# A decoder layer on one core: the first expert's products and gelus issued ahead of the gate, and cross attention's end in another order

## The chip, the cores and the metric

The kernel runs on one core of a Trainium2 chip. The metric is the device time of one execution in microseconds (us); the lower the better. Of the kernel before there are three timed runs and one execution taken by the hardware profiler.

## What is computed

The input x has 4 batches of 512 rows of 128 values, in fp32. Three stages follow each other, each closed by a residual and a layer norm:

```python
x = layernorm(x + self_attention(x))            # 16 heads, relative positions
x = layernorm(x + cross_attention(x, ctx))      # 16 heads, 77 context rows
p = softmax(x @ Wg + bg)                        # gate over E = 8 experts
selected = p * mask_of_the_two_largest(p); selected /= selected.sum(-1) + 1e-8
h = gelu(einsum('bsf,efh->bseh', x, W1) + b1)   # 128 -> 512 for every expert
y = einsum('bseh,ehf->bsef', h, W2) + b2        # 512 -> 128
x = layernorm(x + ffn), with ffn = einsum('bsef,bse->bsf', y, selected)
```

Every expert is computed for every row; the gate only weights the eight results.

## The kernel before, in words

`decoder_kernel` calls `self_attention`, `cross_attention` and `experts` one after the other. The last two are each a block of their own: every engine has its instruction list written out by hand, engines wait for each other through semaphores only, and at the end of a block all engines wait until every one is through (line 787 is cross attention's block).

**Cross attention's end.** The inner loop works in units u of eight heads of 128 rows, eight units to a batch (`CU`). After the last unit of the last batch the three engines run what is left of it (`finish(B - 1, ...)`), mixed with the output projection: per batch b, TensorE transposes the attention result (`turn_at2`), ScalarE copies it (`at2_T`, L959), TensorE multiplies it by wo2 (`cross_out`), VectorE adds the residual and takes the statistics (`sums2`, L995 to L1004), ScalarE takes the root (`root2`, L964), VectorE inverts and normalises (`hat2`, L1009 and L1012), TensorE transposes the result (`turn_x2`), ScalarE copies it twice, as fp32 and rounded to fp32r (`x2_T`, L968 and L969), and VectorE forms the rest x - rounded x (`low2`, L1115). The last 128 rows of the last batch pass through `out_T` on ScalarE (L932), `turn_out` on TensorE (L1246) and `norm` on VectorE (L1080) first. Then `logits(b)` multiplies by the gate's weights (L1291, eight columns wide) and `first_hidden(ch)` (L1303) computes chunks 0 and 1 of the first expert's first product.

**The experts.** A step k is one batch of 512 rows for one expert; there are 32 of them, 8 for each pair of experts. The hidden layer has C = 4 chunks of 128. Every product is three fp32r matmuls of 512 columns (high x high, high x low, low x high), so a step is 4 x 3 matmuls for `hidden` (L1621) and 4 x 3 for `down` (L1640). For each chunk ScalarE applies gelu twice, giving `hf` in fp32 and `hh` in fp32r (L1470, L1474), and VectorE forms `hl` = hf - hh (L1525, `low_chunk`). `down(p, k, c)` waits for `gelu_low`, `hidden` of the next step for `gelu_high` of the same chunk, since it writes the same PSUM bank. `add` (L1548, L1552) weights a step's result by `share` and adds it up. TensorE's order in a `slot` is hidden(k, c), down(k - 1, c) for c = 0 to 3.

**The gate.** VectorE runs 25 short dependent steps (`link`, L1535 to L1717); between the third and the fourth ScalarE takes the exponential (L1459). After steps 14, 18, 21 and 24 (`MEANWHILE`) the chain makes room for one `low_chunk` of step 0. When all 25 are done, `turn_sel` (L1654, 32 matmuls) moves the weights across, ScalarE copies them (`selS`, L1484), and SP writes them to DRAM and reads them back, broadcast, as `share`. In TensorE's list `turn_sel` stands ahead of down(0, 0, 3):

```python
for c in range(2, C):
    hidden(0, 0, c)
...
for c in range(C):
    hidden(0, 1, c)
    if c == C - 1:
        turn_sel()
    down(0, 0, c)
```

Exponential, root and gelu are in different function tables of ScalarE, and each change loads a table (ACT_TABLE_LOAD).

## Time and profile before

| | us |
|---|---|
| three timed runs | 728.16, 728.41, 730.49 |
| their median | 728.41 |
| the profiled execution, whole | 725.53 |
| its span in the trace | 723.8 |
| TensorE busy | 665.4 (92%) |
| ScalarE busy | 563.5 (78%) |
| VectorE busy | 551.8 (76%) |
| GpSimd busy | 345.8 (48%) |
| mean granted TensorE clock | 0.973 of full speed |

All times in the trace count from the start of the span. Self attention ends at about 405 us, cross attention at 528.5, and the experts fill the rest. A busy TensorE is not TensorE at its peak, since the records of overlapping matmuls are joined; the spacing of starts tells its pace. A clock of 1.00 is 2.4 GHz and 0.50 is 1.2 GHz.

### The profile page before, as it was taken

The page shows a single profiled execution, that of the slowest core. Times are in us where ns is not written, and L with a number is a line of the kernel's source. Part 1 is how long each engine was busy: PE and PEld are TensorE (multiplying, and loading weights), DVE is VectorE, ACT ScalarE, POOL GpSimd, SP SyncE. Part 2 cuts the span into 40 slices and gives each one's busy share as a digit, 9 for nine tenths or more (in the row PEclk, how much of TensorE's full clock was granted, in tenths as well). Part 3 has the DMA queues.
Part 4 walks back from the last instruction along what each step waited for, and adds up shares of the span by engine and source line. Part 5 has one row for each costly group of instructions (what it writes and reads, how often), then busy time and mean ns, then how long its engine had stood idle before and what let it go on. Part 6 is the DMA issues. An engine that isn't in the chain of part 4 may idle for free. (4 is left out here: it accounts for less than half of the span.)

```text
span 723.8 us, 16269 instructions
## 1 busy us (share of the span) xinstructions
PE 665.4 (92%) x5628; PEld 494.1 (68%) x5628; DVE 551.8 (76%) x1351; ACT 563.5 (78%) x875; POOL 345.8 (48%) x344
## 2 busy tenths in 40 slices
PE   4889999999999999999998788999689999999993
PEld 1356666676666766667677546888668888888882
DVE  5667777778777787777887498886765887787877
ACT  3668778788887888878865578998478999999993
POOL 4537766777667776777778413225000332133300
PEclk9989999999999999999999999999869999999997
DMA  3799999999999999999992200000004122122101
GB/s 127 297 376 356 392 389 401 400 386 403 393 394 383 380 393 384 381 393 372 394 376 106 60 1 1 1 0 1 1 1 149 65 83 87 30 87 87 58 0 59
DMA packets 34433, 156.48 MB, mean 216 GB/s; under 512 B 5995, under 2 KB 12447, under 8 KB 16959
## 3 DMA queue, kind: packets, MB, share of 16 engines
q1 hardware_dynamic: 33503, 154.56, 56.2%
q10 hardware_dynamic: 864, 1.05, 0.5%
q8 instruction: 40, 0.66, 0.4%
q14 instruction: 26, 0.21, 0.1%
HBM read 83.04 MB, written 72.56 MB: 215 GB/s over the span
## 5 line engine op out<-in xcount | busy, mean ns | idle before, releaser
L305 POOL TENSOR_SCALAR neg<-neg,nmax 128x512 f32<-128x512 f32 x128 | 214.2, 1674 | 98.0 <-DVE nmax L471 95.0
L471 DVE CUSTOM_DVE_ANT_0 neg<-psum,bd 128x512 f32<-128x512 f32 x256 | 175.4, 689 | 78.3 <-PE psum L624 76.3
L370 ACT ACTIVATE staged<-psum 128x1024 f32<-128x1024 f32 x121 | 124.3, 1027 | 54.6 <-PE psum L610 48.4
L377 ACT ACTIVATE probT<-psum 128x512 f32<-128x512 f32 x256 | 149.8, 597 | 17.2 <-PE psum L632 15.2
L632 PE MATMUL psum<-ident,neg 128*128 128x128 f32 x1024 | 155.3, 274 | 2.5 <-POOL neg L305 2.1
L632 PEld LDWEIGHTS psum<-ident,neg 128*128 128x128 f32 x1024 | 126.6, 141 | 30.6 <-issue 8.0
L624 PE MATMUL psum<-ksz,qus 128*128 128x512 f32 x256 | 135.5, 529 | 0.0
L1525 DVE TENSOR_TENSOR hl<-hf,hh 128x512 fp32r<-128x512 f32 x128 | 93.8, 738 | 37.9 <-ACT hh L1474 35.3
L1470 ACT ACTIVATE hf<-psum,b 128x512 f32<-128x512 f32 x128 | 88.2, 689 | 12.5 <-PE psum L1621 5.5
L1474 ACT ACTIVATE hh<-psum,b 128x512 fp32r<-128x512 f32 x128 | 87.3, 682 | 0.0
L610 PE MATMUL psum<-pos,qvs 32*128 32x512 f32 x256 | 64.6, 509 | 17.3 <-issue 10.6
L624 PEld LDWEIGHTS psum<-ksz,qus 128*128 128x128 f32 x256 | 48.6, 190 | 37.2 <-issue 33.9
L648 PE MATMUL psum<-probT,vz 128*32 128x128 f32 x2048 | 69.2, 276 | 0.7 <-ACT probT L377 0.7
L477 DVE TENSOR_SCALAR neg<-neg,nmax 128x512 f32<-128x512 f32 x128 | 65.5, 512 | 0.0
L1369 POOL COPY b2e<-b 128x1 f32 (+1 forms) x8 | 3.9, 482 | 117.5 <-DVE part L1548 70.2
L648 PEld LDWEIGHTS psum<-probT,vz 128*32 128x32 f32 x2048 | 52.0, 109 | 11.5 <-issue 10.4
L610 PEld LDWEIGHTS psum<-pos,qvs 32*128 32x128 f32 x256 | 24.6, 189 | 47.2 <-issue 35.2
L361 ACT ACTIVATE hi<-psum,biasm,lom 128x512 fp32r<-128x512 f32 x48 | 37.3, 777 | 19.8 <-DVE qvs L450 12.2
L1621 PE MATMUL psum<-x2Th,w1h 128*128 128x512 f32 x126 | 50.3, 399 | 2.0 <-ACT hh L1474 1.6
L1640 PE MATMUL psum<-hh,w2h 128*128 128x512 f32 x128 | 50.8, 397 | 0.0
L1640 PE MATMUL psum<-hl,w2h 128*128 128x512 f32 x128 | 50.1, 392 | 0.0
L1640 PE MATMUL psum<-hh,w2l 128*128 128x512 f32 x128 | 50.1, 391 | 0.0
(169 smaller groups left out, 1080.5 us busy)
## 6 DMA issues: line engine op xcount, KB each, us to landing
bd_rows<-staged SPq DMA_DIRECT2D x64, 1026.0 KB, 6.8
bd<-bd_rows SPq DMA_DIRECT2D x64, 1024.0 KB, 10.0
share<-gate_rows SPq DMA_DIRECT2D x8, 1024.0 KB, 4.7
bd_rows<-staged SPq DMA_DIRECT2D x64, 64.1 KB, 7.6
w<-in_w SPq DMA_DIRECT2D x16, 256.0 KB, 3.0
out<-final SPq DMA_DIRECT2D x4, 256.0 KB, 2.2
wst<-in_wst SPq DMA_DIRECT2D x1, 520.0 KB, 6.8
xr<-in_x SPq DMA_DIRECT2D x2, 256.0 KB, 5.4
```

The lines of the kernel that those rows point to most:

```text
L305: pool.tensor_scalar(neg[:, n % NEGS, :], neg[:, n % NEGS, :], nmax[:, n % NEGS:n % NEGS + 1], None, ALU.subtract).then_inc(s_sub, 1)
L370: act.activation(staged[:, 2 * hp:2 * hp + 2, r, 1:ROW], psD, ACT.Copy).then_inc(s_row, 1)
L377: act.activation(probT[:, blk % 2, n % 4, :, :], psT[n % 2].rearrange("p (j i) -> p j i", j=QB), ACT.Exp, scale=-1.0).then_inc(s_exp, 1)
L471: v.tensor_tensor_reduce(neg[:, n % NEGS, :], psA[n % 2], bd[:, h % RING, n % QB, :], -SCALE, HUGE, ALU.add, ALU.min, nmax[:, n % NEGS:n % ...
L610: last = pe.matmul(bank[:, a, :], qvs[band, it % 2, r * P:(r + 1) * P], pos[band, it % HG, :], start=True, stop=True)
L624: pe.matmul(psA[n % 2], qus[:, it % 3, r * P:(r + 1) * P], ksz[:, it % 2, h, :], start=True, stop=True).then_inc(s_ac, 1)
L632: last = pe.transpose(psT[n % 2][:, j * P:(j + 1) * P], neg[:, n % NEGS, j * P:(j + 1) * P], ident[:])
L648: last = pe.matmul(psO[BAND * r:BAND * r + BAND, 0:P], vz[:, it % 2, j, h, :], probT[:, blk % 2, r, j, :], start=j == 0 and h % 2 == 0, st ...
L1470: act.activation(hf[:, c, :], psum[:, c, :], ACT.Gelu_apprx_tanh, bias=w.b1[:, par, c:c + 1]).then_inc(s["gelu"], 1)
L1474: act.activation(hh[:, k % 2, c, :], psum[:, c, :], ACT.Gelu_apprx_tanh, bias=w.b1[:, par, c:c + 1]).then_inc(s["gelu_high"], 1)
L1525: v.tensor_tensor(hl[:, k % 2, c, :], hf[:, c, :], hh[:, k % 2, c, :].bitcast(F32), ALU.subtract).then_inc(s["gelu_low"], 1)
L1640: last = pe.matmul(psum[:, bankY + k % YS, :], parts[0][a][:, par, c, :], parts[1][x][:, k % 2, c, :], start=c == 0 and (a, x) == PASSES[0 ...
```

## The change

- The first expert's chunks 2 and 3 (`first_hidden(2)`, `first_hidden(3)`) and the gelus of chunks 0 and 1 (`first_gelu`) move from the experts' block into cross attention's. So the buffers of `hf` and `hh` are needed earlier: they are laid over `x1` and half of `q2s`, which are moved to the outer scope. A dummy gelu (`mx_spare`) loads ScalarE's gelu table ahead of `x2_T(2)`.
- The zeroing of the gate's selection tile moves to GpSimd's list in cross attention.
- Cross attention's end is reordered: on ScalarE `at2_T(1)` and `at2_T(2)` come ahead of the copy `out_T(3)` and `root2(1)` ahead of `at2_T(3)`; on VectorE `sums2(1)` comes ahead of the last `norm` and `hat2(2)` ahead of `low2(0)`; on TensorE `logits(0)` comes ahead of `turn_x2(1)`.
- In the experts' block ScalarE does the gelus of chunks 2 and 3 first and only then the gate's exponential, and VectorE forms all four `low` chunks of step 0 between the gate's third and fourth steps; the `MEANWHILE` places now take those of step 1. TensorE runs a whole slot (hidden 1, down 0) and three quarters of the next (hidden 2, down 1) ahead of `turn_sel`. ScalarE's copy of the weights comes after step 2's gelus instead of step 1's, and VectorE does both `low(0, 2)` and `low(0, 3)` ahead of `add(0, 0)` and `add(0, 1)`.

The diff, without the hunks that only rename a semaphore or a parameter:

```diff
@@ -71,8 +71,11 @@
...
             x2Tl = lsb("x2Tl", [P, B * S], F32R)
+            q2s = lsb("q2s", [P, B, HG, S], F32R)
             w = ExpertWeights(lsb, sem)
-            cross_attention(nc, t, ident, epsc, attn, xr, c, x2T, x2Th, x2Tl, w, psum)
+            x1 = lsb("x1", [P, NT, D])
+            w.hf, w.hh = x1[:].rearrange("p (c t) d -> p c (t d)", c=HID // P), q2s[:, 0:2, :, :]
+            cross_attention(nc, t, ident, epsc, attn, xr, c, x2T, x2Th, x2Tl, x1, q2s, w, psum)
             experts(nc, t, ident, epsc, x2T, x2Th, x2Tl, w, psum, out)
@@ -753,11 +756,10 @@
...
         rstd = sb("rstd2", [P, NT])
-        x1 = sb("x1", [P, NT, D])
+        mx_spare = sb("gelu_table", [P, 1])
         x1T = x2T[:].rearrange("p (b i) -> p b i", b=B)
...
         q2h = sb("q2h", [P, 2, S], F32R)
-        q2s = sb("q2s", [P, B, HG, S], F32R)
         q2w = sb("q2w", [P, 2, HG, P], F32R)
@@ -839,6 +841,7 @@
...
                 residual(B - 1)
+                pool.memset(w.selw[:], 0.0).then_inc(w.zeroed, 1)
                 for e in range(2):
@@ -968,22 +971,36 @@
...
 
+                def first_gelu(ch):
+                    if ch == 0:
+                        act.wait_ge(w.loaded[0], 48)
+                        act.wait_ge(s["q_tile"], B * T)
+                        act.wait_ge(s["x1bo"], B)
+                    act.wait_ge(w.hidden_ps, ch + 1)
+                    act.activation(w.hf[:, ch, :], psum[:, ch, :], ACT.Gelu_apprx_tanh,
+                                   bias=w.b1[:, 0, ch:ch + 1]).then_inc(w.gelu, 1)
+                    act.activation(w.hh[:, 0, ch, :], psum[:, ch, :], ACT.Gelu_apprx_tanh,
+                                   bias=w.b1[:, 0, ch:ch + 1]).then_inc(w.gelu_high, 1)
+
                 finish(B - 1, CU)
                 at2_T(0)
-                finish(B - 1, CU + 1)
                 at2_T(1)
                 at2_T(2)
+                finish(B - 1, CU + 1)
                 finish(B - 1, CU + 2)
...
                 root2(0)
+                root2(1)
                 at2_T(3)
-                root2(1)
                 x2_T(0)
...
                 root2(3)
+                act.activation(mx_spare[:], epsc[:], ACT.Gelu_apprx_tanh).then_inc(s["warm"], 1)
                 x2_T(2)
+                first_gelu(0)
                 x2_T(3)
+                first_gelu(1)
@@ -1118,15 +1135,15 @@
...
                 sums2(0)
+                sums2(1)
                 for u in range(CU + 3, CU + CLEAD):
                     finish(B - 1, u)
-                sums2(1)
                 hat2(0)
...
                 sums2(3)
+                hat2(2)
                 low2(0)
-                hat2(2)
                 hat2(3)
@@ -1319,8 +1336,8 @@
...
                 turn_x2(0)
+                logits(0)
                 turn_x2(1)
-                logits(0)
                 logits(1)
@@ -1328,6 +1345,8 @@
...
                 logits(3)
+                first_hidden(2)
+                first_hidden(3)
@@ -1343,8 +1362,10 @@
...
         self.order = sb("order", [P, E])
+        self.selw = sb("gate_sel", [P, NT, BAND])
         self.loaded = [sem("e_w_in0"), sem("e_w_in1")]
         self.consts_in, self.logits, self.hidden_ps = sem("e_consts_in"), sem("e_logits"), sem("e_hidden_ps")
+        self.gelu, self.gelu_high, self.zeroed = sem("e_gelu"), sem("e_gelu_high"), sem("e_gate_zeroed")
         self.high, self.split_done, self.shifts = sem("e_w_high"), sem("e_w_split"), sem("e_b2_column")
@@ -1392,7 +1413,7 @@
...
         hit = sb("gate_hit", [P, NT, E])
-        selw = sb("gate_sel", [P, NT, BAND])
+        selw = w.selw
         sel = selw[:, :, 0:E]
@@ -1409,7 +1429,7 @@
...
 
-        names = ["zeroed", "gate_step", "gate_exp", "sel_ps", "selS", "gate_rows", "gelu", "gelu_high", "gelu_low", "out_ps", "weighted",
+        names = ["gate_step", "gate_exp", "sel_ps", "selS", "gate_rows", "gelu_low", "out_ps", "weighted",
                  "acc", "accT_ps", "st", "mv", "sq", "rstd", "shift", "final", "final_act", "stored"]
@@ -1448,41 +1468,40 @@
...
             def _(pool):
-                pool.memset(selw[:], 0.0).then_inc(s["zeroed"], 1)
                 with pool.Fori(1, PAIRS) as p:
...
             def _(act):
-                act.wait_ge(s["gate_step"], 3)
-                act.activation(pr[:], pr[:], ACT.Exp).then_inc(s["gate_exp"], 1)
-
-                def hidden(p, k):
+                def hidden(p, k, chunks=range(C)):
                     par = k // B
...
                         act.wait_ge(w.loaded[par], 48 * (p + 1))
-                    for c in range(C):
+                    for c in chunks:
                         n = C * (STEPS * p + k) + c
...
                         act.activation(hf[:, c, :], psum[:, c, :], ACT.Gelu_apprx_tanh,
-                                       bias=w.b1[:, par, c:c + 1]).then_inc(s["gelu"], 1)
+                                       bias=w.b1[:, par, c:c + 1]).then_inc(w.gelu, 1)
                         if c == 0 and (k >= 2 or not first(p)):
...
                         act.activation(hh[:, k % 2, c, :], psum[:, c, :], ACT.Gelu_apprx_tanh,
-                                       bias=w.b1[:, par, c:c + 1]).then_inc(s["gelu_high"], 1)
+                                       bias=w.b1[:, par, c:c + 1]).then_inc(w.gelu_high, 1)
 
...
 
-                hidden(0, 0)
+                hidden(0, 0, range(2, C))
+                act.wait_ge(s["gate_step"], 3)
+                act.activation(pr[:], pr[:], ACT.Exp).then_inc(s["gate_exp"], 1)
                 hidden(0, 1)
+                hidden(0, 2)
                 act.wait_ge(s["sel_ps"], 1)
                 act.activation(selS[:], psum[:, SEL_BANK, :], ACT.Copy).then_inc(s["selS"], 1)
-                for k in range(2, HEAD):
+                for k in range(3, HEAD):
                     hidden(0, k)
@@ -1510,7 +1529,7 @@
...
                     if step[0] in MEANWHILE:
-                        low_chunk(0, 0, MEANWHILE.index(step[0]))
+                        low_chunk(0, 1, MEANWHILE.index(step[0]))
                     v.wait_ge(s["gate_step"], step[0])
@@ -1531,11 +1550,12 @@
...
                 v.wait_ge(w.logits, 1)
-                v.wait_ge(s["zeroed"], 1)
+                v.wait_ge(w.zeroed, 1)
                 link(v.tensor_tensor(pr[:], psum[:, 4, 0:NT * E].rearrange("p (t e) -> p t e", e=E),
...
                 link(v.tensor_tensor(pr[:], pr[:], per_tile(m[:]), ALU.subtract))
+                low(0, 0)
                 choose(v, link, s["gate_exp"], pr, left, hit, sel, m, w.order, per_tile, all_tiles)
@@ -1558,8 +1578,10 @@
...
 
-                for k in range(1, HEAD):
-                    slot(0, k)
+                for k in range(2, HEAD):
+                    low(0, k)
+                for k in range(2, HEAD):
+                    add(0, k - 2)
                 with v.Fori(0, PAIRS - 1) as p:
@@ -1643,9 +1665,6 @@
...
 
-                for c in range(2, C):
-                    hidden(0, 0, c)
-
                 def turn_sel():
@@ -1663,12 +1682,13 @@
...
 
+                slot(0, 1)
                 for c in range(C):
-                    hidden(0, 1, c)
+                    hidden(0, 2, c)
                     if c == C - 1:
                         turn_sel()
-                    down(0, 0, c)
-                for k in range(2, HEAD):
+                    down(0, 1, c)
+                for k in range(3, HEAD):
                     slot(0, k)
```

## Rows read from the trace of the kernel before

**Rows 1.** Busy time by stretch: window, its length, then engines, clock, DMA share, GB/s

```profile
600.00:700.00 100.00, 100.00 (x443) 82.79 (x442) 79.69 (x112) 93.19 (x148) 23.47 (x20) 1.00 0.19 63
514.20:517.60 3.40, 0.92 (x10) 0.70 (x7) 3.26 (x16) 1.39 (x4) 0.00 (x0) 1.00 0.01 2
517.60:521.00 3.40, 3.39 (x17) 3.29 (x17) 3.29 (x17) 1.38 (x3) 0.00 (x0) 0.50 0.00 0
534.60:538.00 3.40, 3.40 (x9) 2.58 (x9) 3.21 (x11) 3.39 (x7) 0.00 (x0) 0.50 0.00 0
538.00:541.40 3.40, 3.40 (x23) 2.67 (x22) 3.16 (x7) 2.94 (x6) 0.00 (x0) 0.99 0.00 0
```

**Rows 2.** Timeline, TensorE in its steady stretch: start, duration, engine, line

```profile
543.79 0.39 PE L1621 MATMUL psum<-x2Th,w1h 128*128 128x512 f32 x1
...
549.25 0.39 PE L1621 MATMUL psum<-x2Th,w1h 128*128 128x512 f32 x1
```

**Rows 3.** Timeline, VectorE at the end of cross attention

```profile
510.49 0.68 DVE L995 TENSOR_TENSOR y<-psum,xr 128x512 f32<-128x512 f32 x1
...
512.41 0.14 DVE L1009 RECIPROCAL rstd<-rstd 128x4 f32<-128x4 f32 x1
...
518.68 0.66 DVE L1115 TENSOR_TENSOR x2Tl<-x2T,x2Th 128x512 fp32r<-128x512 f32 x1
...
519.47 1.11 DVE L1012 TENSOR_SCALAR y<-y,mv,rstd 128x128 f32<-128x128 f32 x4
```

**Rows 4.** Timeline, ScalarE and TensorE at the end of cross attention

```profile
506.70 0.38 ACT L932 ACTIVATE o2T<-psum 128x256 f32<-128x256 f32 x1 [2.13 <-PE psum L1236]
...
506.98 1.08 ACT L959 ACTIVATE attT<-psum 128x512 f32<-128x512 f32 x2
...
509.51 0.38 PE L1246 MATMUL psum<-ident,o2T 128*128 128x128 f32 x2
...
514.46 0.60 ACT L968 ACTIVATE x2T<-psum 128x512 f32<-128x512 f32 x1 [1.63 <-PE psum L1140]
```

**Rows 5.** Timeline, TensorE's last transposes and logits in cross attention

```profile
520.64 1.11 PE L1140 MATMUL psum<-ident,y 128*128 128x128 f32 x4
...
526.56 1.71 PE L1291 MATMUL psum<-wg,x2T 128*128 128x8 f32 x8
```

**Rows 6.** Timeline, TensorE at the start of the experts

```profile
528.59 0.76 PE L1621 MATMUL psum<-x2Th,w1h 128*128 128x512 f32 x1 [0.32 <-PEq L787]
...
529.58 0.63 PE L1621 MATMUL psum<-x2Th,w1l 128*128 128x512 f32 x1
...
530.01 0.63 PE L1621 MATMUL psum<-x2Th,w1h 128*128 128x512 f32 x1
...
533.13 0.80 PE L1621 MATMUL psum<-x2Th,w1h 128*128 128x512 f32 x1 [1.64 <-ACT hh L1474]
```

**Rows 7.** Timeline, ScalarE and VectorE around the gate's exponential

```profile
528.55 1.28 ACT L1459 ACT_TABLE_LOAD   x1 [1.95 <-PEq L787]
...
529.22 0.29 DVE L1535 TENSOR_TENSOR gate_p<-psum,bg 128x128 f32<-128x128 f32 x1 [1.89 <-POOL gate_sel L1451]
...
530.52 1.28 ACT L1470 ACT_TABLE_LOAD   x1
...
530.60 0.29 DVE L1700 TENSOR_REDUCE gate_m<-gate_p 128x16 f32<-128x128 f32 x1 [0.45 <-ACT gate_p L1459]
...
531.82 0.69 ACT L1470 ACTIVATE hf<-psum,b 128x512 f32<-128x512 f32 x1
```

**Rows 8.** Timeline, the gate's end, its transposes and the first weighted sum

```profile
538.95 0.28 DVE L1717 TENSOR_TENSOR gate_sel<-gate_sel,gate_m 128x128 f32<-128x128 f32 x1
...
540.60 2.46 PE L1654 MATMUL psum<-ident,gate_sel 128*32 128x128 f32 x32
...
542.99 0.50 PE L1640 MATMUL psum<-hh,w2h 128*128 128x512 f32 x1
...
551.10 0.75 DVE L1548 SCALAR_TENSOR_TENSOR part<-psum,b2e,share 128x512 f32<-128x512 f32 x1 [0.34 <-DMA share<-gate_rows]
```

More of the change, by code:

```diff
@@ L741, with cross_attention @@
 HH = H // 2
-def cross_attention(nc, t, ident, epsc, attn, xr, c, x2T, x2Th, x2Tl, w, psum):
+def cross_attention(nc, t, ident, epsc, attn, xr, c, x2T, x2Th, x2Tl, x1, q2s, w, psum):
     with ExitStack() as ctx:
@@ L1402, in experts @@
         share = sb("share", [P, 2, B * S])
-        hf = sb("hf", [P, C, S])
-        hh = sb("hh", [P, 2, C, S], F32R)
+        hf, hh = w.hf, w.hh
         hl = sb("hl", [P, 2, C, S], F32R)
@@ L1434, in _ @@
                         sp.wait_ge(w.loaded[par], 48)
-                        sp.wait_ge(s["gelu_high"], B * C * (2 * p + par - 1))
+                        sp.wait_ge(w.gelu_high, B * C * (2 * p + par - 1))
                         w.load(sp, t, 2 * p + par, par)
@@ L1522, in low_chunk @@
                 def low_chunk(p, k, c):
-                    v.wait_ge(s["gelu_high"], C * (STEPS * p + k) + c + 1)
+                    v.wait_ge(w.gelu_high, C * (STEPS * p + k) + c + 1)
                     v.tensor_tensor(hl[:, k % 2, c, :], hf[:, c, :], hh[:, k % 2, c, :].bitcast(F32),
@@ L1617, in hidden @@
                     if k or not first(p):
-                        pe.wait_ge(s["gelu_high"], n + 1 - C)
+                        pe.wait_ge(w.gelu_high, n + 1 - C)
                     parts = (w.w1h, w.w1l), (x2Th, x2Tl)
@@ L1681, in turn_sum @@
                     pe.wait_ge(s["acc"], E * B - B + b + 1)
-                    pe.wait_ge(s["gelu_high"], C * (E * B - 1) + b + 1)
+                    pe.wait_ge(w.gelu_high, C * (E * B - 1) + b + 1)
                     for q in range(QB):
```

## The prediction

> **What bounds the kernel now.** I read first the busy times by stretch, then the order of time around 505 to 551 us, where the edits are. From 600 to 700 us TensorE is busy without a break at full clock, the others are not [rows 1]; the reader is to see that in the experts only TensorE's work counts. Its pace: two starts that lie one step, 24 matmuls, apart are 5.46 us apart, 0.227 us a matmul [rows 2]. So **the end of the kernel is where TensorE enters this stretch, plus 0.227 us for each matmul still to do**. It enters at 542.99, with the first matmul behind the gate's transposes, down(0, 0, 3) [rows 8]. By then it has done 12 of hidden step 0, 12 of hidden step 1 and 9 of down step 0, 33 in all.
>
> Ahead of that TensorE has two troubles. From 514.2 to 517.6 it is busy for 0.92 of 3.4 us, and from 517.6 it runs at 0.50, that is 1.2 GHz, until 538.0, when the row shows 0.99 again [rows 1]. And it waits: until 533.13 for the first gelu [rows 6], and then for the gate, whose last step ends at 539.23; its transposes begin at 540.60, so TensorE was itself 1.4 us late there [rows 8]. At 1.2 GHz a matmul of 512 columns takes 0.43 us (529.58 to 530.01 [rows 6]).
>
> **The change, part by part.**
>
> *Cross attention's end.* VectorE is the engine without a gap there. sums2(1) began at 510.49, behind the last norm, and hat2(0) at 512.41 [rows 3]: about 1.9 us. In the new order sums2(1) runs while the last norm is still not due. It needs cross_out(1), which waited for ScalarE's copies of 506.98 to 508.06; they stood behind the copy of 506.70, which had waited 2.13 us for TensorE [rows 4]. Put ahead of it, they are done near 506, and sums2(1) can follow sums2(0) at about 508.1 and end at 510.1. The last turn_out then is earlier than 509.51 [rows 4], and norm ends about when it did. So hat2(0) and all behind it come about 1.7 us earlier (1.9 less some 0.2 that norm starts later). hat2(2) ahead of low2(0) gives the tiles another 0.66 us [rows 3]. Hence x2(2) is ready at 520.58 (519.47 + 1.11) - 1.7 - 0.7 = 518.2, and low2(0) at 518.9.
>
> TensorE's transposes of x2(2) began at 520.64 [rows 5]. What is late next is logits(0), now ahead of turn_x2(1): it waits for ScalarE's two copies of 0.60, which begin 0.7 us after turn_x2(0) (the old ones at 514.46 [rows 4]). turn_x2(0) comes behind cross_out(3) at about 513.1, so logits(0) stands from 514.9 to 515.9, turn_x2(1) behind it, x2T(1) at 517.2, and logits(1) from there; at the low clock four row tiles of logits take 1.71 us [rows 5], so turn_x2(2) begins at 518.8, 1.8 us earlier than before. I keep the old distances from here: logits(3), old 526.56 [rows 5], begins at 524.7 and ends at 526.45. Behind it now stand first_hidden(2) and (3), 6 x 0.43 = 2.6, with the drain 2.7: 529.1. The old block change took 0.3 us from the last logits (526.56 + 1.71) to 528.55 [rows 5, 7]: the **new block begins at 529.4**, 0.85 later than 528.55, with 6 matmuls and two pairs of gelus already done.
>
> The dummy gelu costs 1.28 for its table [rows 7] and some 0.3, on a ScalarE that is idle until turn_x2(2) is through: done at 519.6, due at 519.95, nothing. If that cover goes (a faster TensorE), it costs up to 0.4. first_gelu(0) ends at 522.5, ahead of the 523.7 at which x2_T(3) is due. GpSimd's memset takes 0.5 us ahead of weights that are due 17 us later: nothing; it takes away the wait that held the gate's first step until 529.22 [rows 7], worth 0.65.
>
> *The gate.* Steps 1 to 3 take 0.9: 529.45 to 530.4. Four low chunks follow; a subtraction of this shape takes 0.66 [rows 3]. ScalarE does the gelus of chunks 2 and 3 meanwhile: a first pair takes 1.31 (531.82 to 533.13 [rows 6, 7]), a second at most that, 2.6 in all, to 532.0. Then the exponential's table, 1.28 [rows 7], and the exponential, some 0.35: the fourth step begins at 533.7, where it was 530.60 [rows 7]. The low chunks are done at 533.2, so they cost the gate nothing; what costs it is ScalarE's order. From the fourth step to the end were 539.23 - 530.60 = 8.6 with four low chunks inside [rows 7, 8], and there are four again: **the gate ends at 542.3**.
>
> *TensorE.* hidden(0, 1, 0) runs at once, then down(0, 0, 0) waits for the first low chunk, at about 531.2. Ahead of turn_sel stand 42 matmuls from there (down 0: 12, hidden 1: 9, hidden 2: 12, down 1: 9). How long they take is the clock's affair. Before, it came back 4.9 us after TensorE's 512-column matmuls had begun to run without a break (533.13 to 538.0 [rows 1, 6]). I take 5.0 after 531.2: 11.7 matmuls at 0.427, the other 30.3 at 0.227, together 11.9: turn_sel at **543.1**, behind the gate's 542.3, so TensorE sets it. The wait of hidden(0, 2, 0) for gelu(0, 1, 0), near 536.3, is over before TensorE comes there (538).
>
> *Sum.* turn_sel begins 2.5 us later than 540.60 and down(0, 1, 3) as much later than 542.99 [rows 8]. But then 12 + 12 + 12 + 12 + 9 = 57 matmuls are done, 24 more than before, one step of 5.46. Gain 5.46 - 2.5 = **3.0 us**.
>
> *After it.* share landed 10.5 us after turn_sel's start (551.10 - 540.60 [rows 8]), so now at 553.6. VectorE then does two adds, 4 x 0.7, to 556.4, and low(0, 4, 0) to 557.2; down(0, 4, 0) is due two steps and a half after 543.1 + 2.4, at 557.6. That holds with 0.4 to spare, where before the sums had 8 us; each us that share comes later beyond that is a us lost. DMA issues are the same ones in the same order on SP, one step of TensorE's work earlier at most.
>
> *Unknown costs.* When the clock falls and returns: the new stretch between 513.7 and 518.8 has TensorE work of 128 columns or more for some 0.6 us, in a row that dropped the clock it was 0.92 with all [rows 1], so I expect the fall; each us by which the return is earlier or later than 536.2 is 0.47 us (1 - 0.227 / 0.427) of TensorE. Between 3.4 and 7.1 us after 531.2 the gain is 3.8 to 2.0. A table load at the start of the experts' block, for a gelu table that is in place already: between 0 and 1.28 [rows 7] on the gate; TensorE is 0.8 behind it, so at most 0.5 on the end. I take 0, since the loop bodies run all gelus with no load in them. The Trainium skill (ScalarE activation tables: per-element evaluation and per-set limits, section "Table sets in the compiler and the runtime") says that loads are placed per block, which would be that one load.
>
> Here the trace and a rule part. In the rows a load costs 1.28 and the next activation starts at once: 530.52 + 1.28 = 531.80, gelu at 531.82 [rows 7]. The Trainium skill (ScalarE: Activation LUTs, section "What ACT_TABLE_LOAD costs") adds a drain of about 1.38 us, 2.66 for each switch of set; this case's trace disagrees. By that rule the dummy gelu would push x2_T(2) by 1.0 and the exponential would come 1.4 later, gate end 544.3 or so, and the gain, as an estimate, 1.8 us.
>
> **The rivals.**
>
> A. *The clock doesn't fall.* logits(0) and turn_x2(1) lie in the middle of the old pause, and if they are enough, TensorE runs at full clock: the block begins at 525.5 (logits(3) at 522.75, 0.95 for it, 1.4 for six matmuls, 0.3), the fourth gate step at 529.7, its end at 538.3, and TensorE is ahead of the gate. turn_sel at 538.4, gain 2.2 + 5.46 = 7.7: 720.7. For it: the stretch ahead of 514.2 had pauses as well and kept its clock. Against: logits move eight columns, and while TensorE was busy with them, 3.39 of 3.4 us from 517.6, the clock stayed at 0.50 [rows 1].
>
> B. *Faster by little.* The gate becomes the bound: by the sum it ends only 0.8 us ahead of TensorE, since ScalarE's gelus of chunks 2 and 3 stand before the exponential. A load at the block's start (0.5 on the end), a late return of the clock (1.0) or a share too late by a us add up to 1.5 to 2.5. Gain 0.5 to 1.5, at 1.0 727.4.
>
> C. *Slower: the clock stays low through the 42 matmuls.* Their run hangs on gelus and low chunks of 0.7 each one behind the other, and small pauses may keep the clock down. At 1.2 GHz down(0, 1, 3) is later by 0.2 us for each further matmul. The gain is gone if the clock returns after 542.5, 11.3 us after 531.2. If it comes back at 545.7, 34 matmuls are slow, turn_sel is at 547.5 and the kernel 1.5 us slower: 729.9. Against: at 1.2 GHz the gelus keep ahead of TensorE, so there is nothing to pause for, and once turn_sel is past all is dense.
>
> **How the numbers follow.** The sum is against the profiled execution, 725.53 (span 723.8): 722.5. The median of the timed runs is 728.41, 2.9 above it; I carry that over and predict 728.41 - 3.0 = 725.4. The runs spread by 2.3 us, which is about what one more or less slow stretch of TensorE costs, so the median itself can be off by 1. What can be told from no change is 0.3%, 2.2 us, and the forecast is just beyond it. Chances: the forecast (gain 2 to 5) 0.61, A 0.14, B 0.18, C 0.07. Faster by over 0.3%: A, and nine tenths of the forecast's case, 0.69; within 0.3%: the rest of it, B, and a third of C, 0.26; slower 0.05. The range goes from A's 720.7, where 1 in 14 lies below, to 727.9, B's far end.
>
> **What would show it.** The clock's row: low from about 517 or 521 to about 536. hat2(0) near 510.7 and x2(2) at 518.2. The block change near 529.4 (525.5 speaks for A). The exponential's load near 532, the gate's end near 542.3, turn_sel near 543.1, down(0, 1, 3) at 545.5, and no pause of TensorE from there to 700. Wrong would be: turn_sel waiting for the gate by over a us (ScalarE's order costs more than I take), a pause at the first down of step 4 (share), or a gain found elsewhere than ahead of 546.

## The result and the profile after

The changed kernel's median is 724.70 us over 7 runs (722.90 to 727.26), against 728.41 us of the kernel before in as many (726.56 to 731.04). The ratio is 0.9947, 95% interval 0.9923 to 0.9971: faster by 3.9 us, between 2.1 and 5.6. The forecast was 725.4 us, a gain of 3.0.

The profiled execution took 724.65 us, its span is 722.9, only 0.9 less than before. That isn't the gain. The page of the profile after, its first line and the row of the granted clock in 40 slices:

```profile
span 722.9 us, 16273 instructions
...
PEclk9989999999999999999999899999969999999997
```

Before anything of the change runs, this execution was already 2.6 us late: the first `turn_at2`, which both kernels reach with the same instructions, begins at 504.44, where it was 501.82. Both begin cross attention at 405.3. The runs further down don't lay that on the change either: e1 and e9, which are made from the changed kernel, have this instruction at 501.09 and 500.04, and e5, made from the kernel before, at 504.54. Busy times by stretch (window, length, engines, clock, DMA share, GB/s) of the kernel before:

```profile
405.00:412.00 7.00, 6.70 (x38) 6.17 (x39) 2.45 (x12) 3.78 (x7) 1.10 (x2) 0.76 0.54 141
440.00:450.00 10.00, 9.29 (x117) 7.66 (x118) 8.26 (x14) 8.23 (x16) 2.94 (x6) 1.00 0.01 2
```

and of the kernel after, the same two stretches first:

```profile
405.00:412.00 7.00, 6.70 (x27) 5.88 (x28) 1.99 (x10) 3.21 (x6) 1.10 (x2) 0.54 0.52 140
440.00:450.00 10.00, 8.12 (x86) 7.08 (x86) 7.08 (x10) 7.26 (x14) 2.20 (x4) 0.83 0.00 0
514.20:517.60 3.40, 1.87 (x15) 1.64 (x15) 3.29 (x16) 1.57 (x4) 0.00 (x0) 1.00 0.00 0
517.60:521.00 3.40, 2.61 (x22) 2.28 (x22) 3.29 (x15) 2.07 (x4) 0.00 (x0) 0.95 0.01 2
521.00:524.40 3.40, 3.40 (x15) 3.08 (x15) 2.67 (x8) 2.93 (x6) 0.00 (x0) 0.50 0.00 0
534.60:538.00 3.40, 3.40 (x10) 2.59 (x10) 2.62 (x9) 3.36 (x6) 0.00 (x0) 0.54 0.00 0
538.00:541.40 3.40, 3.40 (x16) 2.80 (x15) 3.19 (x11) 3.40 (x7) 0.00 (x0) 1.00 0.00 0
600.00:700.00 100.00, 100.00 (x443) 82.78 (x442) 79.12 (x111) 93.30 (x148) 23.44 (x20) 1.00 0.18 62
```

The clock column is what to look at. After, it was at 1.2 GHz for longer just behind 405 (0.54 against 0.76), and fell a second time between 440 and 450 (0.83 against 1.00), in the same instructions. So from here on I count from the first `turn_at2` ("the anchor": 501.82 before, 504.44 after), where the changed part begins.

Order of time after (start, duration, engine, line), through the end of cross attention and the gate's first steps:

```profile
504.44 0.66 PE L1157 MATMUL psum<-ident,attn 128*128 128x128 f32 x4
...
510.65 0.66 DVE L1012 TENSOR_TENSOR y<-psum,xr 128x512 f32<-128x512 f32 x1
...
513.07 0.17 DVE L1026 RECIPROCAL rstd<-rstd 128x4 f32<-128x4 f32 x1
...
519.55 1.12 DVE L1029 TENSOR_SCALAR y<-y,mv,rstd 128x128 f32<-128x128 f32 x4
...
520.72 1.12 PE L1157 MATMUL psum<-ident,y 128*128 128x128 f32 x4
...
526.65 1.71 PE L1308 MATMUL psum<-wg,x2T 128*128 128x8 f32 x8
...
528.21 0.77 PE L1320 MATMUL psum<-x2Th,w1h 128*128 128x512 f32 x1
...
531.44 0.76 PE L1643 MATMUL psum<-x2Th,w1h 128*128 128x512 f32 x1 [0.32 <-PEq L789]
...
531.54 0.29 DVE L1554 TENSOR_TENSOR gate_p<-psum,bg 128x128 f32<-128x128 f32 x1 [4.13 <-PEq L789]
...
532.52 2.50 DVE L1544 TENSOR_TENSOR hl<-x,q2s 128x512 fp32r<-128x512 f32 x4
...
533.36 0.76 PE L1662 MATMUL psum<-q2s,w2h 128*128 128x512 f32 x1 [0.30 <-DVE hl L1544]
...
533.91 1.28 ACT L1499 ACT_TABLE_LOAD   x1
...
535.21 0.31 ACT L1499 ACTIVATE gate_p<-gate_p 128x128 f32<-128x128 f32 x1
...
535.55 0.29 DVE L1720 TENSOR_REDUCE gate_m<-gate_p 128x16 f32<-128x128 f32 x1 [0.54 <-ACT gate_p L1499]
```

And the gate's end, its transposes, the first down behind them, the first weighted sum and the low chunks behind it:

```profile
543.90 0.28 DVE L1737 TENSOR_TENSOR gate_sel<-gate_sel,gate_m 128x128 f32<-128x128 f32 x1
...
545.15 2.46 PE L1673 MATMUL psum<-ident,gate_sel 128*32 128x128 f32 x32
...
547.54 0.50 PE L1662 MATMUL psum<-q2s,w2h 128*128 128x512 f32 x1
...
555.71 0.75 DVE L1568 SCALAR_TENSOR_TENSOR part<-psum,b2e,share 128x512 f32<-128x512 f32 x1 [0.40 <-DMA share<-gate_rows]
...
558.49 2.49 DVE L1544 TENSOR_TENSOR hl<-x,q2s 128x512 fp32r<-128x512 f32 x4
```

By the clock column further up, TensorE ran at full clock until almost 521.0 (0.95 for the stretch before), at 1.2 GHz from there, and at full clock again just ahead of 538.0. From the anchor: sums2(1) begins at 6.2, where it was 8.7, and hat2(0) at 8.6, where it was 10.6 [rows 3]; `turn_x2(2)` begins at 16.3, where it was 18.8 [rows 5]; logits(3) at 22.2 against 24.7, with the products of chunks 2 and 3 (528.21) now behind them, and so the experts' first matmul at 27.0 against 26.8 [rows 5, 6]; the gate's fourth step at 31.1 against 28.8 [rows 7]; its end (543.90 + 0.28) at 39.7 against 37.4; `turn_sel` at 40.7 against 38.8; the first down at 43.1 against 41.2 [rows 8]. That last one comes 1.93 us later, but behind 57 matmuls instead of 33. At 5.46 us for 24 of them [rows 2] the local gain is 5.46 - 1.93 = **3.5 us**. Nothing is given back later: from 600 to 700 TensorE is busy without a break, and from the anchor to the end of the span it is 218.5 us (722.9 - 504.44) against 222.0 (723.8 - 501.82), again 3.5.

### The profile page after: what moved, and what is told of

It reads as the page before. It is cut to its first block and busy times, and to the rows that moved or that the text cites. A ratio compares the mean times of both kernels' runs of the same rounds, so it can differ in the third digit from the quotient of the medians.

```text
span 722.9 us, 16273 instructions
## 1 busy us (share of the span) xinstructions
PE 668.4 (92%) x5628; PEld 496.9 (69%) x5628; DVE 551.2 (76%) x1351; ACT 566.3 (78%) x877; POOL 345.7 (48%) x344
## 5 line engine op out<-in xcount | busy, mean ns | idle before, releaser
L1544 DVE TENSOR_TENSOR hl<-x,q2s 128x512 fp32r<-128x512 f32 x128 | 93.1, 737 | 35.2 <-ACT q2s L1490 32.8
L1486 ACT ACTIVATE x<-psum,b 128x512 f32<-128x512 f32 x126 | 87.1, 691 | 15.1 <-PE psum L1643 5.1
L1490 ACT ACTIVATE q2s<-psum,b 128x512 fp32r<-128x512 f32 x126 | 86.1, 683 | 0.0
L613 PE MATMUL psum<-pos,qvs 32*128 32x512 f32 x256 | 64.6, 509 | 15.8 <-issue 10.6
L627 PEld LDWEIGHTS psum<-ksz,qus 128*128 128x128 f32 x256 | 48.3, 189 | 37.1 <-issue 33.0
L364 ACT ACTIVATE hi<-psum,biasm,lom 128x512 fp32r<-128x512 f32 x48 | 37.3, 778 | 19.9 <-DVE qvs L453 12.2
L1662 PE MATMUL psum<-q2s,w2h 128*128 128x512 f32 x128 | 50.8, 397 | 0.3 <-DVE hl L1544 0.3
L1662 PE MATMUL psum<-q2s,w2l 128*128 128x512 f32 x128 | 50.3, 393 | 0.0
```

The lines of the kernel that those rows point to most:

```text
L613: last = pe.matmul(bank[:, a, :], qvs[band, it % 2, r * P:(r + 1) * P], pos[band, it % HG, :], start=True, stop=True)
L627: pe.matmul(psA[n % 2], qus[:, it % 3, r * P:(r + 1) * P], ksz[:, it % 2, h, :], start=True, stop=True).then_inc(s_ac, 1)
L1486: act.activation(hf[:, c, :], psum[:, c, :], ACT.Gelu_apprx_tanh, bias=w.b1[:, par, c:c + 1]).then_inc(w.gelu, 1)
L1544: v.tensor_tensor(hl[:, k % 2, c, :], hf[:, c, :], hh[:, k % 2, c, :].bitcast(F32), ALU.subtract).then_inc(s["gelu_low"], 1)
L1662: last = pe.matmul(psum[:, bankY + k % YS, :], parts[0][a][:, par, c, :], parts[1][x][:, k % 2, c, :], start=c == 0 and (a, x) == PASSES[0 ...
```

## The experiments

The timed runs of one kernel spread over 4 to 9 us, so the 6 to 12 runs of each kernel here can tell only about 2 us apart, and many differences between the experiments are smaller. The order of time in the profile is finer, but each kernel has only one profiled execution. The "local gain" below is each kernel's first down behind `turn_sel`, counted from its own anchor, against the 41.17 of the kernel before, plus 5.46 where 24 more matmuls are done by then. Times in us.

| kernel | block start | gate's end | turn_sel | first down | local gain | median | ratio to before, 95% |
|---|---|---|---|---|---|---|---|
| before | 26.8 | 37.4 | 38.8 | 41.2 | 0 | 728.4 | |
| the change | 27.0 | 39.7 | 40.7 | 43.1 | 3.5 | 724.7 | 0.9947 (0.9923 to 0.9971) |
| e1 early work, old order | 29.5 | 42.3 | 42.5 | 44.9 | 1.7 | 727.4 | 0.9977 (0.9952 to 1.0003) |
| e2 new order only | 24.2 | 34.9 | 35.9 | 38.3 | 2.9 | 726.8 | 0.9982 (0.9958 to 1.0005) |
| e3 turn_sel early | 27.0 | 39.7 | 39.8 | 43.8 | -2.6 | 730.7 | 1.0034 (1.0006 to 1.0063) |
| e4 extra matmuls | 24.3 | 37.1 | 37.3 | 39.7 | 6.9 | 722.0 | 0.9901 (0.9869 to 0.9933) |
| e5 the same, no early work | 22.9 | 33.6 | 35.0 | 37.4 | 3.8 | 723.8 | 0.9921 (0.9893 to 0.9949) |
| e6 early low chunks | 27.0 | 39.8 | 40.0 | 42.3 | 4.3 | 724.9 | 0.9938 (0.9915 to 0.9960) |
| e7 e4 and e6 | 24.3 | 37.1 | 38.4 | 40.8 | 5.8 | 722.6 | 0.9913 (0.9883 to 0.9944) |
| e8 no dummy gelu | 27.0 | 39.7 | 40.6 | 43.0 | 3.6 | one run, 726.5 | |
| e9 e6, exponential first | 27.0 | 38.4 | 39.2 | 41.6 | 5.0 | 722.1 | 0.9905 (0.9870 to 0.9940) |
| e10 e9 and extra matmuls | 24.3 | 35.7 | 36.5 | 38.9 | 7.8 | 721.9 | 0.9904 (0.9867 to 0.9941) |
| e11 e10, more of them | 25.0 | 36.4 | 37.9 | 40.3 | 6.3 | 723.0 | 0.9914 (0.9881 to 0.9947) |

The kernel before, run beside them, had medians of 728.61 (e1 to e4), 729.50 (e5 to e8) and 728.28 (e9 to e11; these three ran on another chip than e1 to e8, so they are compared with the others by their ratios). The extra matmuls of e4, e5, e7, e10 and e11 are added work; none of the kernels leaves any of the computation out.

One thing varies with the execution and lies in every local gain: how long the clock is low. Counted from the anchor, it falls to 0.50 between 15.8 and 16.4 us in all thirteen profiles. It is back at 36.2 in the kernel before, at 33.0 to 33.2 in the change, e2, e3 and e8, at 29.6 to 29.8 in e1, e6 and e9, and at 19.4 to 19.8 in the kernels with extra matmuls (e5 and e7 have further falls). While TensorE sets the pace, 3.4 us more or less at the low clock are up to 1.6 us of its work (3.4 x (1 - 0.227 / 0.427)), an estimate. So where two kernels differ in this, a difference of local gains below that isn't shown to come from the edit.

**e1: the early work without the new order.**

```diff
 at2_T(0)
-at2_T(1)
-at2_T(2)
 finish(B - 1, CU + 1)
+at2_T(1)
+at2_T(2)
...
-sums2(1)
 for u in range(CU + 3, CU + CLEAD):
     finish(B - 1, u)
+sums2(1)
...
-logits(0)
 turn_x2(1)
+logits(0)
```

(`root2(1)`, `hat2(2)` and `low2(0)` likewise.)

> The changed kernel, with cross attention's end back in the old order on ScalarE, VectorE and TensorE; the early products and gelus stay. My theory: the new order brings TensorE to turn_x2(2) about 1.8 us earlier and the rest of the gain is the step of TensorE's work put ahead of the gate's transposes, so about half of the gain of 3.7 us goes: 726.5, 1.8 us over the changed kernel. Rival: cross attention's end is hidden behind TensorE at its low clock, which is paid anyway; then it stays at 724.7.

The local gain is 1.7, 1.8 less than the change's, as expected. The median lies 2.7 above the change's, and the intervals overlap, so the rival (724.7) falls by the profile and not by the timed runs. But the clock came back 3.4 us earlier in this profile than in the change's (29.8 and 33.2 behind the anchor), which helps e1, so the 1.8 may be too small and that it meets the number is in part luck.

**e2: the new order without the early work.** The edit is the reverse of e1's, made to the kernel before.

> The kernel before with only cross attention's end in the new order; no early products and gelus. My theory: the experts' block begins 1.8 us earlier and nothing behind it changes, 726.6. Rival (the order is worth nothing because the clock falls earlier or stays low as long): 728.4.

The block, the gate's fourth step and the gate's end all come 2.5 us earlier than before, `turn_sel` 2.9: the time from the block's start to the gate's end didn't change (10.6 in both). My 1.8 was too small. The rival falls by the profile; the timed runs (1.3 us faster, from 3.1 faster to 0.4 slower) can't decide between the two. Together with e1: order alone 2.9, early work alone 1.7, both 3.5. They don't add up. In e1 TensorE is ready 0.2 us behind the gate, which sets `turn_sel`; in the change it is 1.0 behind it and sets it itself. The order brings the gate 2.5 us forward, and TensorE, at 1.2 GHz for the first part of its 42 matmuls, follows only 1.8 of it. In e1 TensorE did all of them at full clock, since the clock was back there at the block's start; how much of the missing 1.1 us is this, and how much the gate, the pair doesn't show.

**e3: the gate's transposes back ahead of down(0, 0, 3).**

```diff
-slot(0, 1)
 for c in range(C):
-    hidden(0, 2, c)
+    hidden(0, 1, c)
     if c == C - 1:
         turn_sel()
-    down(0, 1, c)
-for k in range(3, HEAD):
+    down(0, 0, c)
+for k in range(2, HEAD):
```

(On ScalarE the copy of the weights comes behind step 1's gelus again.)

> The changed kernel, with the gate's transposes back ahead of down(0, 0, 3), and ScalarE's copy of the weights back behind step 1's gelus. My theory: the gate ends about 12.7 us after the block's start whatever TensorE does, TensorE has only 18 matmuls left ahead of the transposes instead of 42 and stands idle for 4 to 5 us; the whole gain is lost and a little more, 728.5 to 730. Rival (the gain comes from the early products and gelus themselves): 724.7 to 725.5.

Its gate's last step and its transposes, in order of time:

```profile
541.98 0.28 DVE L1735 TENSOR_TENSOR gate_sel<-gate_sel,gate_m 128x128 f32<-128x128 f32 x1
...
542.31 4.05 PE L1672 MATMUL psum<-ident,gate_sel 128*32 128x128 f32 x32 [4.56 <-DVE gate_sel L1735]
```

and busy times by stretch, columns as above, for the end of the wait and for the transposes:

```profile
541.70:542.30 0.60, 0.00 (x0) 0.00 (x0) 0.55 (x2) 0.00 (x0) 0.00 (x0) 1.00 0.00 0
542.30:546.30 4.00, 3.99 (x33) 3.25 (x33) 0.00 (x0) 0.00 (x0) 0.00 (x0) 0.57 0.01 4
```

The gate ends exactly where it does in the change, 39.7 behind the anchor, and TensorE has stood idle for 4.56 us ahead of it. The transposes then take 4.05 us, where they took 2.46 [rows 8]: the clock still read 1.00 through the wait and fell just as they began (0.50 from 542.5 to 545.9). Against the change this is 0.7 us more to the first down and 24 matmuls fewer by then, 6.1 us in all; the median of 730.7 is a little beyond the 728.5 to 730 expected. So the early work by itself makes the gate end later and the kernel slower (1.0034, with the whole interval above 1); it pays only with the step of other work in front of the transposes. This is the clearest of the experiments.

**e4: extra matmuls in the pauses of cross attention's end.**

```diff
+def keep(bank, n):
+    for _ in range(n):
+        pe.matmul(psum[:, bank, :], w.w1h[:, 0, 0:P], w.w1h[:, 0, :], start=True, stop=True)
...
 finish(B - 1, CU + 4)
+pe.wait_ge(w.split_done, 1)
+keep(5, 6)
 turn_at2(3)
+keep(5, 2)
 cross_out(3)
 turn_x2(0)
+keep(7, 5)
 logits(0)
 turn_x2(1)
+keep(7, 2)
 logits(1)
+keep(7, 2)
```

> The changed kernel with 17 extra matmuls of 512 columns, whose results nobody reads, in TensorE's pauses at cross attention's end. If the clock then doesn't fall (my rival A), the experts' block begins about 3.9 us earlier and the gate ends the wait: gain over before 7.7, 720.7. If the clock falls anyway, or falls only a little later: 724 to 725.5, since the extra matmuls sit in pauses; if they delay the transposes instead, over 725.5.

Busy times by stretch, columns as above:

```profile
514.20:517.60 3.40, 3.39 (x23) 2.82 (x23) 3.29 (x15) 1.27 (x3) 0.00 (x0) 1.00 0.00 0
517.60:521.00 3.40, 3.18 (x20) 2.63 (x20) 3.27 (x16) 2.44 (x4) 0.00 (x0) 0.86 0.01 2
521.00:524.40 3.40, 3.40 (x18) 2.90 (x17) 2.41 (x6) 2.17 (x6) 0.00 (x0) 0.64 0.00 0
524.40:530.00 5.60, 4.59 (x24) 3.07 (x22) 2.10 (x5) 4.29 (x8) 0.00 (x0) 1.00 0.00 0
530.00:540.00 10.00, 9.05 (x37) 6.69 (x38) 8.91 (x27) 9.94 (x16) 0.00 (x0) 1.00 0.01 2
```

and TensorE at the block's start, at the transposes and behind them:

```profile
528.38 0.47 PE L1653 MATMUL psum<-x2Th,w1h 128*128 128x512 f32 x1 [0.32 <-PEq L789]
...
530.30 0.47 PE L1672 MATMUL psum<-q2s,w2h 128*128 128x512 f32 x1 [0.98 <-DVE hl L1554]
...
541.35 2.46 PE L1683 MATMUL psum<-ident,gate_sel 128*32 128x128 f32 x32
...
543.74 0.50 PE L1672 MATMUL psum<-q2s,w2h 128*128 128x512 f32 x1
```

The clock still fell, but only from 520.1 to 523.5 (hence 0.86 and 0.64 in the second and third rows): 3.4 us instead of 17. The block begins 24.3 behind the anchor, 2.7 earlier than in the change, and TensorE is now ahead: it waits 0.98 us for the first low chunk, and `turn_sel` follows the gate's end by 0.2. Local gain 6.9, against the 7.7 that rival A gave for a clock that never falls; the median is 6.65 below that of before, between the two cases of the expectation. The 13.6 us at the low clock that the change has beyond e4 therefore cost it some 3.4 us (6.9 - 3.5), an estimate from one profile of each.

**e5: the same extra matmuls, without the early work.** The edit is e4's, made to e2's kernel.

> The kernel before with cross attention's end in the new order and the 17 extra matmuls, but without the early products and gelus. If the clock is a cost of its own, apart from the step of work ahead of the gate, the block begins some 1.4 us earlier than with the early products, the gate ends 10.7 us behind it at the latest, and down(0, 0, 3) comes 35.9 us after the first transposes of cross attention's end, where it was 41.17: gain over before 5.3, 723.1. Rival (the clock only shows where TensorE is loaded with the early products): as the new order alone, a gain of 2.9.

The block did begin 1.4 us earlier than in e4, and the gate ended 10.6 behind it. But the local gain is 3.8, not 5.3: `turn_sel` came 1.4 behind the gate, not with it. Without the early work TensorE waits again for the first gelu behind the exponential (1.69 us), and the granted clock was down again in part of the block (0.57 from 527 to 531 and 0.57 from 534 to 538). My 5.3 had left that out. With the extra matmuls the early work is worth 3.2 us (6.9 - 3.8), without them 0.6 (3.5 - 2.9). That is by one profile each, and e5's has two falls of the clock, 3.4 us each, that e4's hasn't. The timed runs give another picture, 1.8 us between the medians with the extra matmuls and 2.1 without, and the intervals overlap in both pairs. So that the early work is worth less without the extra matmuls is not shown. The rival's 2.9 isn't met either.

**e6: the first two low chunks early, on an idle VectorE.**

```diff
+w.hl = q2s[:, 2:4, :, :]
...
+def first_low(ch):
+    v.wait_ge(w.gelu_high, ch + 1)
+    v.tensor_tensor(w.hl[:, 0, ch, :], w.hf[:, ch, :], w.hh[:, 0, ch, :].bitcast(F32),
+                    ALU.subtract).then_inc(w.gelu_low, 1)
 low2(1)
 low2(2)
+first_low(0)
 low2(3)
+first_low(1)
...
-low(0, 0)
+for c in range(2, C):
+    low_chunk(0, 0, c)
```

(TensorE's first downs also wait for the gate's first step, here and in e7, e9, e10 and e11.)

> The changed kernel, with the first two low chunks of step 0 done on VectorE in cross attention's block, where it is idle. My theory: the gate is VectorE's own chain, so it ends 1.3 us earlier, but TensorE is 1.0 us behind the gate there and gains only what its first wait in the block was, about 0.6: gain over before 4.1 against 3.5 (in the profile, turn_sel 40.1 us after the first transposes against 40.7). Rival (the gate's end is what holds the transposes): 1.3 more, turn_sel at 39.4.

The theory fell at its first half. The last early low chunk, the gate's fourth step and the transposes:

```profile
533.73 0.69 DVE L1553 TENSOR_TENSOR q2s<-x,q2s 128x512 fp32r<-128x512 f32 x1 [0.40 <-ACT q2s L1499]
...
535.35 0.29 DVE L1732 TENSOR_REDUCE gate_m<-gate_p 128x16 f32<-128x128 f32 x1 [0.93 <-ACT gate_p L1508]
...
544.19 2.46 PE L1685 MATMUL psum<-ident,gate_sel 128*32 128x128 f32 x32
```

The fourth step stands 31.1 behind the anchor, as in the change, to the hundredth, and waits 0.93 us for the exponential instead of 0.54. The gate isn't VectorE's chain there but ScalarE's: two pairs of gelus, a table load, the exponential. That is what the prediction had said ("The low chunks are done at 533.2, so they cost the gate nothing; what costs it is ScalarE's order"), and what I had given up when I wrote this expectation. The 0.8 us more of local gain than the change's come from TensorE, which began its downs earlier and whose clock was back sooner (it was at 1.00 from 534.6 to 538.0, where the change has 0.54); it then waits for the gate. Whether the earlier downs brought the clock back or only this execution did is not shown. So the 4.1 expected was met (4.3), but not for the reason given: that is luck. The timed runs show no gain over the change.

**e7: e4 and e6 together.**

> The changed kernel with the extra matmuls and the early low chunks. With TensorE's clock up, the gate is the bound, so here the same 1.3 us of VectorE must show in full: gain over before 8.2 against 6.9, turn_sel 36.0 us after the first transposes against 37.3, about 720.2. Rival: TensorE or ScalarE's gelus take the place of the gate at once, and it stays at 6.9.

The gate's end stays at 37.1, once more: the same theory fails by the same test. The local gain, forecast at 8.2, is even 1.1 less than e4's. Two of TensorE's starts, with the wait ahead of each:

```profile
535.15 0.50 PE L1663 MATMUL psum<-x2Th,w1h 128*128 128x512 f32 x1 [1.01 <-ACT q2s L1509]
...
536.63 0.74 PE L1684 MATMUL psum<-q2s,w2h 128*128 128x512 f32 x2 [0.52 <-DVE q2s L1563]
```

Behind the early downs TensorE runs into the gelus of step 1, which come only behind the exponential, and waits there (1.01 and 0.52). From 537.0 to 540.4 the granted clock was 0.54, and `turn_sel` came 1.4 behind the gate.

**e8: without the dummy gelu.**

```diff
-act.activation(mx_spare[:], epsc[:], ACT.Gelu_apprx_tanh).then_inc(s["warm"], 1)
```

> The changed kernel without the dummy gelu. The table load then comes behind x2_T(2), ahead of the first real gelu; it ends about when x2_T(3) is due, so by the rows (1.28 for a load) nothing is lost, or at most 0.2 us: block start 27.0 us after the first transposes of cross attention's end, as with it. With 2.66 for a load, x2_T(3) and logits(3) would come 1.2 to 1.4 later.

ScalarE's copy of x2T(2), the load, and the experts' first matmul:

```profile
522.68 0.60 ACT L971 ACTIVATE x2T<-psum 128x512 f32<-128x512 f32 x1 [1.68 <-PE psum L1156]
...
524.02 1.28 ACT L980 ACT_TABLE_LOAD   x1 [0.26 <-PE psum L1319]
...
532.24 0.76 PE L1642 MATMUL psum<-x2Th,w1h 128*128 128x512 f32 x1 [0.32 <-PEq L789]
```

The load moved to 524.02 and the block still begins 27.0 behind its anchor (505.25). The dummy gelu is worth nothing that can be measured, and the load costs its 1.28.

**e9: the exponential first.** Made to e6's kernel.

```diff
-hidden(0, 0, range(2, C))
 act.wait_ge(s["gate_step"], 3)
 act.activation(pr[:], pr[:], ACT.Exp).then_inc(s["gate_exp"], 1)
+hidden(0, 0, range(2, C))
...
-for c in range(2, C):
-    low_chunk(0, 0, c)
...
-MEANWHILE = 14, 18, 21, 24
+MEANWHILE = {11: (0, 2), 14: (0, 3), 17: (1, 0), 20: (1, 1), 22: (1, 2), 24: (1, 3)}
```

> The kernel of e6 (early low chunks) with the gate's exponential ahead of the gelus of chunks 2 and 3 again, and their low chunks between later steps of the gate. New theory after e6 and e7: the gate's fourth step hangs on ScalarE (two pairs of gelus, then a table load), so it now comes 2.0 us after the block's start instead of 4.0, and the gate ends 11.9 behind it instead of 12.65. But TensorE at its low clock sets turn_sel, so the time stays where e6 had it: gain 3.5 to 4.5. Rival (the gate still sets the transposes here): 0.7 more than e6.

ScalarE's load and the gate's fourth step:

```profile
526.98 1.28 ACT L1507 ACT_TABLE_LOAD   x1 [3.25 <-PEq L790]
...
528.68 0.29 DVE L1730 TENSOR_REDUCE gate_m<-gate_p 128x16 f32<-128x128 f32 x1 [0.62 <-ACT gate_p L1507]
```

The fourth step begins 28.6 behind the anchor (500.04), 2.5 earlier than in e6, and the gate ends 1.4 earlier although six low chunks now lie behind the fourth step instead of four. So it was ScalarE's order that held the gate. `turn_sel` follows by 0.8, the local gain is 5.0, 0.8 over e6 (unrounded): the rival's number, not mine, since TensorE's low stretch was short in both and the gate had set the transposes in e6.

**e10: e9 and the 17 extra matmuls.**

> e9 with the 17 extra matmuls. With the clock up, ScalarE's gelu of chunk 2 comes 4.3 us after the block's start and TensorE waits for it some 1.5 us; gate end and TensorE both arrive near 36.3 us after the first transposes, against 37.3 in e4: gain over before 7.9, 720.5, if the clock stays up from 523. If the wait drops the clock again as in e7, 6 to 7.

The gate ends at 35.7, `turn_sel` comes at 36.5, local gain 7.8, as expected and the largest of all. TensorE waited 1.21 us for the gelu of step 1, and the clock, which had been low for 3.4 us around 523, stayed up. The median, 721.9, is 1.4 above the one expected.

**e11: nine more extra matmuls,** five in cross attention's end and four ahead of hidden(0, 2, 0). (The expectation counts one fewer, four in cross attention's end and 25 in all; the kernel has five and 26.)

> e10 with 4 more extra matmuls in cross attention's end and 4 ahead of hidden(0, 2, 0), 25 in all. If the clock then doesn't fall at all between 505 and 700, gain over before 8 to 9 (719.5 to 720.5); if the extra matmuls now lie in TensorE's way instead of its pauses, up to 1 us less than e10.

It came out worse than e10, by 1.5 us where up to 1 was allowed for. The clock fell for as long as in e10 (from 521.7 to 525.1), and the additional matmuls put off `turn_x2(2)` from 16.8 to 17.4 and `turn_sel` by 1.5: local gain 6.3.

By the timed runs, e4, e9 and e10 are all 1.0% faster than before, about 3 us faster than the change (their intervals and its own overlap), and can't be told apart; by the profile e10 is the best (7.8). e9 gets its 1.0% with no extra work at all.

## Why the prediction was right

- **What bounds the kernel.** Right: the gain from the anchor to the end of the span (3.5) is that at the first down behind `turn_sel` (3.5), in this and, within 0.1, in every other kernel here. It is 0.5 above the sum since the block began 0.6 earlier than forecast.
- **The order of cross attention's end.** Right in its mechanism, too small in its size: taken at 1.8 us for TensorE, measured at 2.5 (`turn_x2(2)` at 16.3 instead of 18.8, and e2's block as much earlier). x2(2) was ready at 520.67, 16.2 behind the anchor, where the sum had 16.4. The difference lies behind that: logits(1) ran at full clock (1.06 us), while the sum gave it the 1.71 of the low clock, and it began 0.3 earlier than in the sum.
- **The block's start.** Forecast 0.85 later than before, measured 0.2 later (27.0 against 26.8), for the same reason.
- **The gate.** From the block's start to its end 12.9 were forecast, 12.7 measured, with ScalarE's gelus and table load ahead of the exponential as the cause. e6, e7 and e9 show that cause: taking two low chunks off VectorE there leaves the fourth step where it was, and putting the exponential first brings it 2.5 us forward. The wait on the memset is gone too: the gate's first step begins 0.1 behind the block's start, where it was 0.6; 0.65 were forecast for it.
- **TensorE behind the gate by 0.8.** Measured 1.0. The clock was back 4.3 us after the first down (533.36), where 5.0 after 531.2 were assumed (533.8 when counted from the anchor). The return came at 33.2 behind the anchor, 34.4 in the sum. That it came so near is partly luck: in e6 and e9, whose TensorE has the same work up to the experts' block, it came at 29.6. The prediction's own span for it was 32.8 to 36.5.
- **The step ahead of the transposes, 5.46 us.** Right, and e3 shows it: without the step the kernel loses 6.1 us against the change, the 5.46 and 0.7 more since the transposes ran at the low clock, and ends up 2.6 slower than before.
- **share.** It landed 10.6 behind `turn_sel` (10.5 forecast), the low chunks of step 4 followed the sums at 558.49, and TensorE didn't pause.
- **Rival A** (the clock doesn't fall) didn't happen. Its price of 7.7 can't be checked exactly: e4 reached 6.9 with a fall of 3.4 us, and e10's 7.8 has the exponential moved as well. **Rival B**'s gate limit is real (e1, e4, e6), but TensorE was later. **Rival C** (the clock stays low) didn't happen. Later falls in that stretch do occur: e5 and e7 had one shortly ahead of the transposes, and `turn_sel` came 1.4 behind the gate in both, far from the whole gain; what brought them is not shown.
- **The table loads.** No load came at the start of the experts' block: ScalarE's first instruction there is a gelu, and its first load is that of 533.91. The Trainium skill (ScalarE activation tables: per-element evaluation and per-set limits, section "Table sets in the compiler and the runtime") has loads placed per block; if the kernel's blocks are meant, the trace disagrees where the table is already in place. Behind a load the next activation starts at once (533.91 + 1.28 = 535.19, the exponential at 535.21). The 2.66 us of the Trainium skill (ScalarE: Activation LUTs, section "What ACT_TABLE_LOAD costs") fail here as they did in the rows of before, and so does the gain of 1.8 us worked out from them (its 544.3 for the gate's end is also 0.6 more than 542.3 + 1.4, and the text doesn't say from what).
- **What was missing** was what the two parts give each on its own. The text reads as if the early step were the gain. By the profiles it is 0.6 us on top of the new order, which alone gives 2.9; the medians give it 2.1. Of the two parts the timed runs settle only that the early work without the step in front of the transposes is a loss (e3).

## What to carry to other kernels

Count from the last point that two kernels reach with the same instructions: here executions differed by up to 5.5 us before the change began, and the whole-kernel difference of the two profiles (0.9 us) hid a gain of 3.5. When work is moved ahead of a dependent chain, ask what the other engine will be doing when the chain ends; the early work paid only because 24 independent matmuls stood in front of the instruction that waits. And where a chain crosses engines, find which one holds its next step before shortening another: the wait in front of the fourth step named ScalarE all along.

## What was unexpected

- The same instructions ran 2.6 us apart in the executions of the two kernels (405.3 to 501.82 and to 504.44), with a fall of the granted clock between 440 and 450 in one alone. The kernel before spread from 723.1 to 731.8 over 29 runs. I ascribe that spread to such falls; the profiles show them, but no run held the clock fixed, so it is not shown.
- Seventeen matmuls of 512 columns that nobody needs, 0.23 us each in pauses, took the stretch at 1.2 GHz from 17 us to 3.4. By the profile that is 3.4 us, by the medians 2.7, with intervals that overlap.
- 32 narrow transposes took 2.46 us at full clock and 4.05 behind a wait of 4.56 us; the clock read 1.00 through the wait and fell only when they had begun.
- By one profile each, early work and new order are worth 1.7 and 2.9 us alone and 3.5 together, and the extra matmuls 3.4 on top of both: what an edit is worth hung on which of gate and TensorE came last, and on how long the clock stayed low in that execution.
- The clock fell at 15.8 to 16.4 us behind the anchor in all thirteen profiles, also with 17 or 22 extra matmuls ahead of the block; with these it only came back earlier.
